# A graph layer whose node stage is divided anew among VectorE, ScalarE and GpSimd

## What was changed

Normalising becomes one subtract-multiply for each tile, by mean and 1/std, half of the tiles on VectorE and half on GpSimd; the relu is done by ScalarE as it moves the transposed rows out of PSUM, straight into hT_all, so that the copy of them by a transfer is gone. ScalarE also moves P to its store buffer. The bias b1 goes from P to Q, and the last bias from x to the output, each as a matmul of one row of ones. The range check of the receivers takes the absolute distance from the window's middle (on ScalarE) and one maximum in place of a maximum and a minimum. The loops over steps are written out, x is loaded ahead of the receivers, and its later parts are issued between the stores of P.

```diff
                 def keep(q):                                   # SyncE
-                    sp.wait_ge(s.hT_ok, q.i + 1)
-                    sp.dma_start(hT_all[:, q.span(QUAD * L)], hT[:, q.k % 4, :]).then_inc(hT_kept[q.k % 4], 16)
...
-                load_x(0)
-                sp.dma_start(recv[0:NG - 1, :], ...).then_inc(s.dst_in, 16)
-                for c in range(1, NXC):
-                    load_x(c)
+                for c in range(3):
+                    load_x(c)
+                sp.dma_start(recv[0:96, :], ...).then_inc(s.dst_in, 16)
+                sp.dma_start(recv[96:NG - 1, :], ...).then_inc(s.dst_in, 16)
...
+                for q in range(NQ):
+                    if q in (0, 3, 8):
+                        load_x(3 + (0, 3, 8).index(q))
+                    if q == 8:
+                        load_x_rest()
+                    if q == 11:
+                        store_locals()
+                    store_P(Step(q))
...
-                    nc.gpsimd.tensor_tensor(x_all[:, q.span(QUAD), :], x_all[:, q.span(QUAD), :],
-                                            c2_all[:, :].unsqueeze(1).to_broadcast([L, QUAD, D]), ALU.add)
+                def normalise(q):                              # GpSimd
+                    pool.wait_ge(s.rstd_ok, q + 1)
+                    pool.wait_ge(s.agg_ok, QUAD * (q + 1))
+                    if q >= 2:
+                        pool.wait_ge(s.hT_ps, q - 1)
+                    for t in (2, 3):
+                        n = q * QUAD + t
+                        h = nc.gpsimd.tensor_scalar(h_quad[:, q % 2, t, :], x_all[:, n, :], mv[:, n, 0:1], rstd[:, n:n + 1],
+                                                    ALU.subtract, ALU.mult)
+                    h.then_inc(s.h_more, 1)
...
-                    for t in range(QUAD):                      # ScalarE
-                        h = nc.scalar.activation(h_quad[...], x_all[...], ACT.Relu, bias=shift[...], scale=rstd[...])
-                    nc.scalar.copy(hT[:, q.k % 4, :], hT_bank[q.k % 2][:, :]).then_inc(s.hT_ok, 1)
+                def keep_hT(q):                                # ScalarE
+                    act.wait_ge(s.hT_ps, q + 1)
+                    nc.scalar.activation(hT_all[:, q * QUAD * L:(q + 1) * QUAD * L], hT_bank[q % 2][:, :], ACT.Relu).then_inc(s.hT_ok, 1)
+
+                def take_P(q):
+                    for half in range(2):
+                        act.wait_ge(s.P_ps, 2 * q + half + 1)
+                        if half == 0 and q >= 4:
+                            act.wait_ge(P_st[q % 4], 16 * (q // 4))
+                        nc.scalar.copy(P_out[:, q % 4, 2 * half:2 * half + 2, :],
+                                       P_bank[q % 2][half][:, :].rearrange("p (t c) -> p t c", t=2)).then_inc(s.P_ok, 1)
...
+                for q in range(NQ):
+                    keep_hT(q)
+                    if q >= 1:
+                        take_P(q - 1)
+                    if q + 3 < NQ:
+                        take_std(q + 3)
+                    if q == 4:
+                        act.wait_ge(s.local_ok, 1)
+                        nc.scalar.activation(spread[0:NG, :], local[0:NG, :], ACT.Abs, bias=middle[0:NG, 0:1]).then_inc(s.spread_ok, 1)
...
-                def take_P(q, half):                           # VectorE
-                    nc.vector.tensor_tensor(P_out[...], P_bank[q.k % 2][half][...], b1_all[...], ALU.add).then_inc(s.P_ok, 1)
+                def normalise(q):                              # VectorE
+                    dve.wait_ge(s.rstd_ok, q + 1)
+                    dve.wait_ge(s.agg_ok, QUAD * (q + 1))
+                    if q >= 2:
+                        dve.wait_ge(s.hT_ps, q - 1)
+                    for t in range(2):
+                        n = q * QUAD + t
+                        h = nc.vector.tensor_scalar(h_quad[:, q % 2, t, :], x_all[:, n, :], mv[:, n, 0:1], rstd[:, n:n + 1],
+                                                    ALU.subtract, ALU.mult)
+                    h.then_inc(s.h_ok, 1)
+
+                stage0 = {2: place_iota, 3: count_locals, 5: take_most, 6: find_faults,
+                          8: lambda: turn_rows(0), 10: lambda: turn_rows(1), 13: split_w1c, 20: take_flag}
+                for q in range(3):
+                    take_stats(q)
+                    aggregate(q)
+                for q in range(NQ):
+                    invert_std(q)
+                    normalise(q)
+                    if q + 3 < NQ:
+                        take_stats(q + 3)
+                        aggregate(q + 3)
+                    if q in stage0:
+                        stage0[q]()
...
                 def make_Q(g):                                 # TensorE, edge stage
-                    nc.tensor.matmul(node_bank[1][:, 0:HID], hTw[:, g.k % 2, :], w1b[:, :], start=True, stop=True).then_inc(s.Qw_ps, 1)
+                    nc.tensor.matmul(node_bank[1][:, 0:HID], hTw[:, g.k % 2, :], w1b[:, :], start=True, stop=False)
+                    nc.tensor.matmul(node_bank[1][:, 0:HID], ones[0:1, :], b1_row[:, :], start=False, stop=True).then_inc(s.Qw_ps, 1)
...
                         for k in range(2):
-                            mm = nc.tensor.matmul(node_bank[0][:, 0:D], U[:, k, :], u2[:, k, :], start=(k == 0), stop=(k == 1))
-                        mm.then_inc(s.o_ps, 1)
+                            nc.tensor.matmul(node_bank[0][:, 0:D], U[:, k, :], u2[:, k, :], start=(k == 0), stop=False)
+                        nc.tensor.matmul(node_bank[0][:, 0:D], ones[0:1, :], c2_row[:, :], start=False, stop=True).then_inc(s.o_ps, 1)
```

More of the change, by code:

```diff
@@ L97, in bass_gnn_preln_layer_kernel @@
         u2 = sb("u2", [L, 2, D])
-        c2_all = sb("c2_all", [L, D])
+        c2_row = sb("c2_row", [1, D])
         ident = sb("ident", [L, L])
@@ L104, in bass_gnn_preln_layer_kernel @@
         one_col = sb("one_col", [L, 1])
+        middle = sb("middle", [L, 1])
         ones = sb("ones", [L, L])
@@ L141, in bass_gnn_preln_layer_kernel @@
         local_row = early(GE, dt=bf16)
+        spread = recv.bitcast(f32)
         first = early(1)
@@ L148, in bass_gnn_preln_layer_kernel @@
         stats = early(2, QUAD * 6)
[L149 to L152, removed]
+        mv = early(NT, 2)
+        std = early(NT)
+        rstd = early(NT)
         P_out = early(4, QUAD, HID)
@@ L341, in _, with store_locals @@
                     sp.dma_start(c1[:, :], ea_b1.rearrange("(k p) -> p k", p=L)).then_inc(s.weights_in, 16)
-                def keep(q):
-                    sp.wait_ge(s.hT_ok, q.i + 1)
-                    if q.turn is not None:
-                        apart(sp)
-                    sp.dma_start(hT_all[:, q.span(QUAD * L)], hT[:, q.k % 4, :]).then_inc(hT_kept[q.k % 4], 16)
                 def store_P(q):
                     sp.wait_ge(s.P_ok, 2 * (q.i + 1))
-                    if q.turn is not None:
-                        apart(sp)
                     sp.dma_start(P_rows[bass.ds(q.i, 1)].rearrange("o p t c -> (o p) t c"),
                                  P_out[:, q.k % 4, :, :]).then_inc(P_st[q.k % 4], 16)
[L357 to L367, removed]
+                def store_locals():
+                    sp.wait_ge(s.tail_masked, 1)
+                    sp.dma_start(local_dram, local[0:NG, :]).then_inc(s.local_st, 16)
+                    sp.wait_ge(s.row_ok, 2)
+                    sp.dma_start(local_row_dram, local_row[0:NG, :]).then_inc(s.local_st, 16)
                 def edge_slice(g, size):
@@ L472, in windowed @@
                     sp.wait_ge(s.local_st, 32)
-                    for b in range(4):
-                        sp.wait_ge(hT_kept[b], 16 * ((NQ + 3 - b) // 4))
+                    sp.wait_ge(s.hT_ok, NQ)
                     sp.wait_ge(s.zeroed, 1)
@@ L542, in _ @@
                 nc.gpsimd.memset(zeros[:], 0.0).then_inc(s.zeroed, 1)
[L545 to L561, removed]
-                    nc.gpsimd.tensor_tensor(x_all[:, q.span(QUAD), :], x_all[:, q.span(QUAD), :],
-                                            c2_all[:, :].unsqueeze(1).to_broadcast([L, QUAD, D]), ALU.add).then_inc(s.x_biased, 1)
@@ new lines, in _ @@
+                for q in range(7):
+                    normalise(q)
+                pool.wait_ge(s.h_more, 7)
+                pool.wait_ge(s.spread_ok, 1)
+                pool.wait_ge(s.consts, 8)
+                pool.wait_ge(s.zeroed, 1)
+                q0 = (NG - 1) // 32 * 32
+                nc.gpsimd.affine_select(out=local[q0:NG, 0:OVER], in_=local[q0:NG, 0:OVER], compare_op=ALU.not_equal,
+                                        fill=OUTSIDE, base=q0 - (NG - 1), pattern=[[0, OVER]],
+                                        channel_multiplier=1).then_inc(s.tail_masked, 1)
@@ L567, in windowed @@
+                pool.wait_ge(s.tail_masked, 1)
+                for q in range(7, NQ):
+                    normalise(q)
                 def windowed():
@@ L629, in take_std @@
+                act.wait_ge(s.consts, 8)
```

(194 more changed lines are left out.)

48 lines of the change are left out of this document (16 added, 32 removed).

## What the kernel has to compute

```python
h = maximum(layernorm(x), 0)                                   # (x - mean) / sqrt(var + 1e-5)
rel = relu(concat([h[src], h[dst], edge_attr]) @ re_w1 + re_b1) @ re_w2 + re_b2
agg = segment_sum(rel, dst)
out = x + relu(concat([h, agg]) @ ea_w1 + ea_b1) @ ea_w2 + ea_b2
```

## The kernel as it stood

| | |
|---|---|
| time, median of three runs | 2113.25 us |
| profiled execution: its time, its span | 2107.57 us, 2105.8 us |
| TensorE, matmuls | 1892.4 us busy, 90% |
| VectorE | 1760.3 us busy, 84% |
| ScalarE | 1519.0 us busy, 72% |
| GpSimd | 1521.3 us busy, 72% |
| mean clock granted to TensorE | 0.98 of full speed |

### Its profile

The page is one execution under the profiler, slowest core; times in us unless marked ns, Lnnn a source line. Parts: engine busy times, 40 slices in busy tenths (PEclk is TensorE's granted clock), DMA queues, the critical chain, the costliest instruction groups (busy, mean ns, idle before and its releaser), DMA issues.

```text
span 2105.8 us, 58711 instructions
## 1 busy us (share of the span) xinstructions
PE 1892.4 (90%) x14932; PEld 1814.6 (86%) x14932; DVE 1760.3 (84%) x3874; ACT 1519.0 (72%) x3792; POOL 1521.3 (72%) x1608
## 2 busy tenths in 40 slices
PE   4769888899999999999999999999999999999997
PEld 3568888888999998999999899899998988998996
DVE  6968888888888888888888888888888888888885
ACT  4647666677777777777777777777777777777774
POOL 2467777777777777777777777777777777777773
PEclk9989999999999999999999999999999999999998
DMA  7777677777777777777777777777777777777773
GB/s 231 271 247 218 208 211 217 211 214 221 224 221 222 221 223 221 222 221 223 222 222 221 221 225 221 223 220 225 219 224 223 220 222 218 226 222 223 225 226 94
DMA packets 257544, 462.79 MB, mean 220 GB/s; under 512 B 72772, under 2 KB 172652, under 8 KB 257500
## 3 DMA queue, kind: packets, MB, share of 16 engines
q1 hardware_dynamic: 181804, 256.34, 39.1%
q0 software_dynamic: 75264, 205.62, 33.9%
q10 hardware_dynamic: 432, 0.33, 0.1%
HBM read 397.39 MB, written 50.83 MB: 213 GB/s over the span
## 4 chain that ended last, share of the span: by engine, by line
PE 26%; POOL 26%; DMA 20%; issue 13%; DVE 10%; SPq 2%; ACT 1%; POOLq 1%; DVEq 0%; ACTq 0%
POOL area L582 26%; DMA area<-P_dram,idx 18%; PE bank L1114 3%; PE bank L1118 3%; PE bank L1115 3%; PE bank L1117 3%; PE bank L1116 3%; DVE bank L908 3%; DVE hlo L935 2%; PE bank L1145 2%; PE bank L1146 2%; PE bank L1096 2%; DMA e_in<-in_edge_attr 2%; DVE elo L919 2%; DVE oh L927 1%
## 5 line engine op out<-in xcount | busy, mean ns | idle before, releaser
L582 POOL DMA_INDIRECT area<-P_dram,idx x1568 | 1482.8, 946 | 486.5 <-issue 431.4
L716 ACT ACTIVATE hhi<-bank 128x512 fp32r<-128x512 f32 x784 | 473.2, 604 | 428.7 <-DVE bank L908 320.9
L908 DVE TENSOR_TENSOR bank<-bank,area 128x512 f32<-128x512 f32 x784 | 544.2, 694 | 172.8 <-DMA area<-P_dram,idx 153.5
L935 DVE SCALAR_TENSOR_TENSOR hlo<-bank,hhi 128x512 fp32r<-128x512 f32 x784 | 538.0, 686 | 6.0 <-ACT hhi L716 0.3
L1114 PE MATMUL bank<-whi,ehi 128*128 128x256 f32 x1568 | 507.6, 324 | 31.6 <-DVE hlo L935 31.1
L1145 PE MATMUL bank<-hhi,oh 128*128 128x258 f32 x1568 | 475.6, 324 | 0.0
L1118 PE MATMUL bank<-Qlo,ohT 128*128 128x256 f32 x1568 | 444.6, 284 | 0.0
L1117 PE MATMUL bank<-Qhi,ohT 128*128 128x256 f32 x1568 | 444.6, 284 | 0.0
L1115 PE MATMUL bank<-wlo,ehi 128*128 128x256 f32 x1568 | 444.3, 283 | 0.0
L1116 PE MATMUL bank<-whi,elo 128*128 128x256 f32 x1568 | 443.6, 283 | 0.0
L919 DVE TENSOR_TENSOR elo<-bank,ehi 128x256 fp32r<-128x256 f32 x784 | 329.8, 421 | 105.1 <-ACT ehi L710 94.3
(11 more groups left out here) (74 smaller groups left out, 2267.7 us busy)
## 6 DMA issues: line engine op xcount, KB each, us to landing
e_in<-in_edge_attr SPq DMA_DIRECT2D x112, 896.0 KB
row<-local_row_dram SPq DMA_DIRECT2D x112, 448.0 KB, 5.2
area<-P_dram,idx POOLq DMA_INDIRECT x1568
sums_dram<-zeros SPq DMA_DIRECT2D x116, 129.0 KB
win<-sums_dram SPq DMA_DIRECT2D x112, 129.0 KB
sums_dram<-win_out SPq DMA_DIRECT2D x112, 129.0 KB
P_dram<-area SPq DMA_DIRECT2D x25, 512.0 KB, 3.4
S_in<-sums_dram SPq DMA_DIRECT2D x98, 129.0 KB
```

What stands on the lines that cost most here:

```text
L582: nc.gpsimd.indirect_dma_start(out=P_in[:, b, t, :], out_offset=None, in_=P_dram[:, :], in_offset=bass.IndirectOffsetOnAxis(ap=idx[:, g.k ...
L716: nc.scalar.activation(hhi[:, v.k % 2, :, 0:HID], pre[v.k % 2], ACT.Relu).then_inc(s.hi_ok, 1)
L908: nc.vector.tensor_tensor(pre[b], pre[b], P_in[:, g.k % 2, 2 * at:2 * at + 2, :], ALU.add).then_inc(s.pre_ok, 1)
L935: nc.vector.scalar_tensor_tensor(hlo[:, b, :, 0:HID], pre[b], 0.0, hhi[:, b, :, 0:HID].bitcast(f32), ALU.max, ALU.subtract).then_inc(s.lo_ ...
```

## Timing with the edit

Change in run time: -1.5%.

The changed kernel took 2078.80 us (median of four runs, 2077.76 to 2080.41) against 2111.66 us for the kernel before in its runs beside it: a ratio of 0.9848, 95% interval 0.9829 to 0.9867. The profiled execution took 2077.76 us with a span of 2075.8 us; before it was 2107.57 and 2105.8 us.

What follows compares the result with a forecast made beforehand. TensorE was to bound the first stage: 25 steps at 2.6 us (65 us) from near 12 us plus some 3 us end near 80 instead of 110, saving 30 us; with 2 us allowed for the edge stage, 2085 us, range 2074 to 2101.

Steps and rivals of the forecast that it cites:

- VectorE paces the first stage at 3.28 us a step, and TensorE follows it: First stage before the change: VectorE's statistics recur every 3.28 us per step of 512 nodes; TensorE keeps pace easily.
- VectorE's step shrinks to about 2.2 us, with 0.2 to 0.3 us for a subtract-multiply of 128 columns: First stage: VectorE loses two P evictions and the shift, gains two subtract-multiplies of 0.2 to 0.3 us; about 2.2 us.
- GpSimd needs about 0.4 us for a tile: First stage: from 1.448 us for 512 columns, GpSimd takes about 0.4 us for 128, twice a step.
- not the limit: First stage: GpSimd's two tiles a step, about 0.4 us each, do not set the pace.
- TensorE's step of 2.4 us, 2.6 with waits and a lower clock: First stage: TensorE becomes the limit; 0.65 us plus eight records of 0.217 is 2.4 us, some 2.6 with waits.
- the prediction had 3 us: First stage: the absolute values and the row turning cost some 3 us.
- The stage starts near 12 us and ends near 80: First stage: steps start near 12 us as x loads first; the end moves from 110 to near 80, saving 30 us.
- The edge stage hides the added matmuls, with 2 us allowed: Edge stage: 0.76 us of bias matmuls per group goes into TensorE's 0.94 us idle while gathers set the pace; 2 us allowed.
- The other side: TensorE becomes the limit of the edge stage: Edge stage: idle time can't be used; 112 times 0.76, 85 us, less 30 gives 2168 us; slower had 0.07.

## Afterwards

### Why the prediction was right, and where its terms were off

The prediction was 2085 us in a range of 2074 to 2101; 2078.80 us was measured, 32.9 us less than the kernel before in the runs beside it. The main cause is that VectorE does less in each step of the first stage, above all that it no longer evicts P: with those two evictions alone put back on VectorE the kernel took 2101.31 us, 22.5 of the gain were gone, and VectorE's step was 3.14 us again (3.28 before, 1.94 after). The first gather of P starts 33.5 us earlier than before; putting back the evictions took 24.6 of this, putting all four tiles on VectorE 5.7, and the old order of the loads 4.0. These are 34.3 us together, so that, if they add up, little is left for what was not put back alone: the transfer of the transposed rows and the dearer range check.

- *VectorE paces the first stage at 3.28 us a step, and TensorE follows it.* Right in full, as the run with the evictions put back shows. After the change TensorE sets the pace, at 2.17 us.
- *VectorE's step shrinks to about 2.2 us, with 0.2 to 0.3 us for a subtract-multiply of 128 columns.* It is 1.94 us (statistics start at 49.76 and again at 51.70 us), with 0.33 us for each of its two tiles. With all four tiles on VectorE its step was 2.40 us, above TensorE's 2.17, and the kernel took 2081.9 us: GpSimd's half is worth some 3 us by the runs and 5.7 us at the first gather.
- *GpSimd needs about 0.4 us for a tile.* The step that was most mis-sized: it took a quarter of the addition over 512 columns, but 830 ns were measured. Two tiles take 1.64 us, still inside the 1.94 of VectorE, so "not the limit" held all the same.
- *TensorE's step of 2.4 us, 2.6 with waits and a lower clock.* Two errors that nearly cancel. From 44.8 us on 14 steps ran at 2.17 us with a granted clock of 1.00 and no waits. The 11 steps before took from 11.6 to 44.8 us, 3.0 each. There TensorE idled 6.5 us, and twice, at the start and behind the longest wait, the eight records of P took 3.2 and 3.3 us in place of 1.9. VectorE was behind from 24 us on: it waited for the absolute values that ScalarE computes between evictions (3.6 us), took the maximum (2.02 us) and turned the receivers (two times 2.14 us). For these the prediction had 3 us, a term sized at a third of the 9.9 us measured. From 11.6 to the last matmul at 77.2 us 25 steps average 2.6, so that the sum came out so near is partly luck.
- *The stage starts near 12 us and ends near 80.* The first transpose ran at 11.6, and the last store of P was issued at 77.9 us, against 110.0 before: 32 us where 30 were forecast. With the old order of the loads put back alone the kernel took 2081.26 us, so the earlier x is worth about 2.5 us by the runs; at the first gather it is 4.0 us.
- *The edge stage hides the added matmuls, with 2 us allowed.* Right in kind and near in size: without them the kernel took 2075.5 us, 3.3 less, and from the first gather to the end 1990.1 us passed without them, 1991.9 to 1993.9 in four kernels that have them, so they cost 1.5 to 3.8 us. Their prices were too low: the wide matmul was put at 0.43 us, and the chain shows 0.62; the narrow one was put at 0.32, and the chain shows 0.41 where the pair was doubled.
- *The other side: TensorE becomes the limit of the edge stage.* It was nearer than its chance said. With the two matmuls in each group doubled, TensorE was busy all the time from 500 us on, a group took 17.88 us where the gathers need 17.49, and the kernel took 2112.54 us: all of the gain was gone.

Of the remaining 6 us between 2085 and 2078.8, 2 are the stage's earlier end, net of what the edge stage gave back: the span shrank by 30.0 us where 28 were forecast. The rest is mostly the yardstick: the prediction subtracted from a median of 2113.25 us, three runs, while 22 further runs of the same kernel have medians of 2109.83 (nine) and 2109.05 us (thirteen).

In the trace after, matmul records cover 174.70 us of the 176 from 1000 us on, ten groups. And yet with a further pair of matmuls, which adds 0.65 us to the chain, a group took only 0.39 us more than the gathers need: some 0.26 us of it found room, or 2.6 us in ten groups. The Trainium skill, "Perfetto Trace Analysis", section "Identifying the Most-Contended Engine", says that matmul busy time is no good measure of how near TensorE is to its peak; this trace agrees: 1.3 us of idle time in ten groups understated the room that was left.

### What to carry to other kernels

When one engine paces a stage, first take from it what another engine that idles can do at the same price: here the two evictions of P (587 ns each on ScalarE, about 680 on VectorE) brought some 22 us, where splitting the tiles with GpSimd and reordering the loads brought about 3 each. Work that moves into a later stage must be held against the pace-setter there and against the idle time of the engine that gets it; here a pair of bias matmuls in each of the 112 groups was nearly free (1.5 to 3.8 us in all), and a second pair cost some ten times as much (33.7 us). One-off work that stands in the queue of a pacing engine costs its own time and the waits that it brings (here 6.3 us of VectorE's work on the receivers and a wait of 3.6 us), so it should belong where that engine is ahead; no run moved it there.

### What was not expected of the hardware

GpSimd's time doesn't follow the columns: a subtract-multiply over 128 columns took 830 ns, an addition over 512 columns 1448 ns (two different operations, so the part that doesn't depend on columns is not isolated).

VectorE's subtract-multiply took 372 ns on average while GpSimd ran the same one on other tiles, with a longest of 479 ns, and 342 ns (longest 348) in the kernel with all four tiles on VectorE and none on GpSimd. The Trainium skill, "SBUF — State Buffer", section "Who interferes with whom", says that such VectorE instructions can enter a mode with two ports, of which one pair is shared with GpSimd, and that the later one then blocks fully. The trace agrees in direction only: the slowing was 30 ns on average, far from the 830 ns of a GpSimd instruction. No run shows whether these instructions were in that mode.

A matmul of a row of ones, with one row in the contraction, isn't cheaper than a full one: 0.62 us in the chain for 256 columns, right behind a full one of 0.43 us. Where two such matmuls stood one behind the other, the chain had 0.62 us for the first and 0.43 for the second. The difference of 0.19 us is close to the 182 ns of the weight-load record of such a matmul; whether that load is what the first one pays for was not tried.
